# Score passes of a graph attention kernel: five of six as two matmuls of 256 columns

## The diff under test

In each slot the first score pass (high by high, chunk 0) stays one matmul of 512 columns and opens the accumulation for the whole bank. Each of the other five becomes two matmuls, one for each half of 256 columns, one right after the other with the same weights. `three_passes` is no longer called for the scores, but still for everything else.

```diff
-                for cc in range(C):
-                    block_keys = slice(j * KEYS, (j + 1) * KEYS)
-                    last = three_passes(ps[:, S_BANK + j % S_BANKS, :], mt_hi[par][:, cc, :],
-                                        mt_lo[par][:, cc, :], kt_hi[:, cc, block_keys],
-                                        kt_lo[:, cc, block_keys], cc == 0, cc == C - 1)
+                bank = S_BANK + j % S_BANKS
+                pe.matmul(ps[:, bank, :], mt_hi[par][:, 0, :], kt_hi[:, 0, j * KEYS:(j + 1) * KEYS],
+                          start=True, stop=False, skip_group_check=True)
+                passes = ((mt_hi, kt_lo, 0), (mt_lo, kt_hi, 0), (mt_hi, kt_hi, 1), (mt_hi, kt_lo, 1),
+                          (mt_lo, kt_hi, 1))
+                for w, m, cc in passes:
+                    for h in range(KEYS // D):
+                        cols = slice(j * KEYS + h * D, j * KEYS + (h + 1) * D)
+                        last = pe.matmul(ps[:, bank, h * D:(h + 1) * D], w[par][:, cc, :], m[:, cc, cols],
+                                         start=False, stop=(w is mt_lo and cc == C - 1),
+                                         skip_group_check=True)
                 last.then_inc(s_ready, 1)
```

## The program it belongs to

```python
lQ = masked_x @ Wlq;  lK = x @ Wlk;  lV = x @ Wlv + blv       # 4096 x 256 each
gQ = masked_x @ Wgq;  gK = x_bar @ Wgk;  gV = x_bar @ Wgv + bgv
es = masked_x @ Wes;  eV = masked_x @ Wev + bev
local_scores = lQ @ lK.T * scale
local_scores = jnp.where(adj_matrix, local_scores, -1e9)
max_score = max(max(local_scores, axis=1), global_scores, es)
le, ge, ee = exp(... - max_score)
denom = sum(le) + ge + ee
res = le / denom @ lV + ge / denom * gV + ee / denom * eV
x_recon = jnp.maximum(res, masked_x)
return _layernorm(x + x_recon)
```

## Where the time went without the edit

| | before |
|---|---|
| median of 3 runs | 810.85 us (810.45 to 811.66) |
| the profiled execution's own time | 811.36 us |
| its span in the trace | 809.6 us |
| TensorE matmul busy | 797.9 us (99%), 5214 matmuls |
| TensorE weight load busy | 721.2 us (89%), 5214 loads |
| VectorE busy | 646.7 us (80%) |
| ScalarE busy | 339.0 us (42%) |
| GpSimd busy | 252.5 us (31%) |
| chain that ended last: share of TensorE | 95% |

### Its profile

The page is one execution under the profiler, slowest core; times in us unless marked ns, Lnnn a source line. Parts: engine busy times, 40 slices in busy tenths (PEclk is TensorE's granted clock), DMA queues, the critical chain, the costliest instruction groups (busy, mean ns, idle before and its releaser), DMA issues.

```text
span 809.6 us, 16990 instructions
## 1 busy us (share of the span) xinstructions
PE 797.9 (99%) x5214; PEld 721.2 (89%) x5214; DVE 646.7 (80%) x1382; ACT 339.0 (42%) x594; POOL 252.5 (31%) x295
## 2 busy tenths in 40 slices
PE   8999999999999999999999999999999999999997
PEld 7898899999999999999999999999999999999986
DVE  3778778888887878888887878888887878888876
ACT  2451533444444433444444433444444434444442
POOL 0003223333323333333323333332323333333321
PEclk9999999999999999999999999999999999999999
DMA  7212588687878898787888888787888888787863
GB/s 221 85 52 53 176 242 247 213 232 225 231 225 219 237 249 241 221 234 215 227 228 219 239 245 239 225 231 212 230 232 215 243 244 238 225 227 223 248 168 90
DMA packets 153685, 171.37 MB, mean 212 GB/s; under 512 B 46912, under 2 KB 129472, under 8 KB 153664
## 3 DMA queue, kind: packets, MB, share of 16 engines
q1 hardware_dynamic: 153664, 171.11, 75.1%
HBM read 101.32 MB, written 69.73 MB: 211 GB/s over the span
## 4 chain that ended last, share of the span: by engine, by line
PE 95%; DVE 3%; issue 1%; ACT 1%; POOL 0%; POOLq 0%; DVEq 0%; ACTq 0%
PE ps L502 31%; PE ps L503 31%; PE ps L504 31%; PE ps L524 1%; DVE turned L934 1%; DVE v_sum L820 0%; PE ps L516 0%; DVE score L903 0%; PE ps L618 0%; ACT val L692 0%; PE ps L591 0%; ACT score L727 0%; DVE pt_lo L941 0%; ACT xs_hi L687 0%; PE ps L510 0%
## 5 line engine op out<-in xcount | busy, mean ns | idle before, releaser
L442 POOL TENSOR_SCALAR score<-adj_in 128x1024 f32<-128x1024 uint8 x128 | 135.5, 1058 | 510.2 <-DVE pt_lo L941 407.2
L738 ACT ACTIVATE pt_hi<-score 128x512 fp32r<-128x512 f32 x250 | 157.7, 631 | 321.2 <-PE ps L504 313.4
L502 PE MATMUL ps<-val,pt_hi 128*128 128x256 f32 x1024 | 285.5, 279 | 1.2 <-DVE pt_lo L941 0.9
L503 PE MATMUL ps<-val,pt_hi 128*128 128x256 f32 x1024 | 282.9, 276 | 0.0
L504 PE MATMUL ps<-val,pt_lo 128*128 128x256 f32 x1024 | 282.8, 276 | 0.0
L903 DVE CUSTOM_DVE_ANT_0 score<-ps,score 128x512 f32<-128x512 f32 x256 | 173.8, 680 | 86.0 <-PE ps L504 83.2
L502 PEld LDWEIGHTS ps<-val,pt_hi 128*128 128x128 f32 x1024 | 192.3, 188 | 13.6 <-DVE pt_lo L941 3.2
L503 PEld LDWEIGHTS ps<-val,pt_hi 128*128 128x128 f32 x1024 | 192.4, 188 | 11.4
L504 PE MATMUL ps<-kt_hi,mt_lo 128*128 128x512 f32 x512 | 202.4, 395 | 0.0
L503 PE MATMUL ps<-kt_lo,mt_hi 128*128 128x512 f32 x512 | 202.4, 395 | 0.0
L502 PE MATMUL ps<-kt_hi,mt_hi 128*128 128x512 f32 x512 | 201.7, 394 | 0.2 <-DVE mt_lo L784 0.2
(11 more groups left out here) (98 smaller groups left out, 582.3 us busy)
## 6 DMA issues: line engine op xcount, KB each, us to landing
spare<-turned SPq DMA_DIRECT2D x125, 512.0 KB, 4.2
score<-spare SPq DMA_DIRECT2D x500, 128.0 KB, 3.8
adj_in<-in_adj_dram SPq DMA_DIRECT2D x64, 256.0 KB, 3.5
x_in<-in_x_dram SPq DMA_DIRECT2D x8, 512.0 KB, 3.8
m_in<-in_L_gnn_masked_x_dram SPq DMA_DIRECT2D x64, 64.0 KB, 2.9
fin_in<-in_L_gnn_masked_x_dram SPq DMA_DIRECT2D x32, 128.0 KB, 2.3
fin_in<-in_x_dram SPq DMA_DIRECT2D x32, 128.0 KB, 4.6
out_dram<-y SPq DMA_DIRECT2D x32, 128.0 KB, 3.1
```

The costliest lines, as they stand in the source:

```text
L442: gp.tensor_scalar(score[par][:, cols], adj_in[:, cols], -1.0, MASKED, ALU.add, ALU.mult).then_inc(bias_ready, 1)
L502: pe.matmul(o, w_hi, m_hi, start=start, stop=False, skip_group_check=True)
L503: pe.matmul(o, w_hi, m_lo, start=False, stop=False, skip_group_check=True)
L738: act.activation(by_squares(pt_hi[g % 2][:]), transposed(i, par, g, by_tensor_engine(i, par, g)), ACT.Copy).then_inc(pt_hi_ready, 1)
```

## Measured

New time over old: 1.0157, so slower.

| | before | after |
|---|---|---|
| median | 811.16 us (810.45 to 811.66, 4 runs) | 824.14 us (823.44 to 824.55, 4 runs) |
| ratio after to before | | 1.0157 (95% interval 1.0144 to 1.0169) |
| span of the profiled execution | 809.6 us | 822.7 us |
| TensorE matmuls, weight loads | 5214, 5214 | 6494, 6494 |
| a steady slot (with no self term) | 2.760 us | 2.827 us |

The account below looks back on a forecast made before the run. The prediction took TensorE to bound the kernel: 5 x 256 x 0.0057 = 7.3 us saved by split score passes, nothing given back, so 810.85 becomes 803.6 us, with a range from 801.0 to 807.6 us.

Parts of the forecast that it names:

- TensorE bounds the kernel, and a slot's cost is the kernel's: Steady stretch, 400 to 500 us: TensorE busy all 100 us, VectorE 82, DMA share 0.83; a slot's TensorE cost is the kernel's.
- Two passes of 256 cost 0.0057 us less than one of 512: Score passes: five splits in each of 256 slots save 0.0057 us each, 7.3 us in all.
- The pitch of the value passes carries over to the split ones, since they load weights just as often: Split score passes: 0.1138 us per 256 columns, as in value passes; weight loads should hide, as there every 0.114 us.
- Nothing else changes: Columns, weights, accumulation order and waits stay; VectorE and transfers fill about 1% more of a slot, nothing given back.
- The strongest way to the other side: a surcharge of the mt weights and their operands, 816.2 us: Split score passes at the self passes' price: 0.2367 us each, 0.0042 more than now; slower by over 0.2%: 0.07.
- The range, 801.0 to 807.6 us, and 0.07 for slower: Whole kernel: range around the predicted 803.6 us; 0.07 is the chance of slower by over 0.2%.

## Afterwards

### Why the prediction was wrong

The main cause: TensorE has two pitches for the same 256-column float32r matmul with its weight load, 113.3 and 117.8 ns from start to start at the same granted clock of 1.00. The stream keeps the one it is in, and rows of 512-column passes can change it. In the kernel before, rows of six whole passes kept the fast one. The changed slot has a single whole pass, and in all 33 slots where it started in the fast pitch it ended it; only the slot right behind the self term is fast, one of eight. So the value passes, whose instructions are unchanged, went from 1.365 to 1.413 us a slot in seven of eight slots, and make about three quarters of the loss (0.327 of 0.433 us a tile). The proof is in two kernels with the same ten score matmuls a slot: with the two whole passes side by side 805.0 us, with two split ones between them 825.9 us.

- **TensorE bounds the kernel, and a slot's cost is the kernel's.** Right. It was busy all of the 100 us looked at, before and after, and a tile that became 0.433 us longer gives 32 x 0.433 = 13.9 us, against 13.1 us between the spans.
- **Two passes of 256 cost 0.0057 us less than one of 512.** Right as a price at the fast pitch only, and right by luck. The prediction's own two prices, 0.2325 and 0.2275 us, differ by 0.0050, which would have given 6.4 us less and 804.4 us; no working stands behind the 0.0057. To the nanosecond it is 232.5 - 2 x 113.33 = 5.8 ns. With four passes split and the fast pitch kept, the kernel took 805.0 us against 811.7, 6.7 us less; 4 x 256 x 0.0057 gives 5.8. At the slow pitch two halves cost 2 x 117.8 = 235.6 ns, more than the 232.5 ns of a whole pass.
- **The pitch of the value passes carries over to the split ones, since they load weights just as often.** This is the step that failed. The value passes had 0.1138 us behind a row of six whole passes that had started fast, and the prediction took it for the price of a 256-column pass anywhere. It is the price in one state, and the change removed the row that kept that state. How often weights are loaded does not decide: with only the last pass split, 19 loads a slot, every second slot is slow and the kernel takes 817.3 us; with 22 loads, the two whole passes side by side, it takes 805.0. With all six passes split, 24 loads a slot, eight slots in a row ran at 113.3 ns and the steady ones at 117.8.
- **Nothing else changes.** Wrong by the largest term: the untouched value passes of a slow slot pay 0.048 us more. The prediction priced only the five passes that the diff names.
- **The strongest way to the other side: a surcharge of the mt weights and their operands, 816.2 us.** The direction was the one that came, the mechanism not, and the loss was more than twice as large. Split passes with mt weights ran at 113.3 ns in the kernel of 805.0 us, but for the first half behind the whole ones, and value passes without them at 117.8 ns after the change. The 0.1183 us of the self passes, which hinted at it, is a mean of pitches that swing: the six self passes of 258 columns follow at 114, 120, 115, 121, 120 and 118 ns before the change.
- **The range, 801.0 to 807.6 us, and 0.07 for slower.** The range covers little more than the rounding of the starts, since 0.0033 and 0.0067 us a pass give 806.6 and 802.3 us, and the 0.07 had only the surcharge behind it. That two whole passes in a row had 226 and 236 ns in the kernel before, a spread of 10 ns for one instruction at one clock, stood in its trace to the nanosecond, and said that the price of a pass depends on what ran ahead. So did three slots early in that trace, where the value passes took 1.41 us.

By the Trainium skill, TensorE: Matmul & The Clock Gate, section Back-to-back issue gap, the spacing in a stream of pairs of load and matmul is set by both, and an isolated gap at the full clock is N / 2.4 + 2.5 ns; an estimate by that formula is 109.2 ns for 256 columns and 215.8 for 512. The traces here fit the first half as far as they go: the pitch goes with the time from a load to its matmul, 110 or 115 ns. The passes here stand in a stream, and the formula is below all that they show, 113.3 or 117.8 ns and 226 to 236 ns; the measurement decides.

### What to carry to other kernels

Where TensorE never idles, read the pitch of one and the same instruction in several places, to the nanosecond, before it is used as a price: if it has two levels, the order of the neighbours is a cost of its own, and a local edit can shift all that follows. After such an edit look first at the passes that were not touched. Here splitting four of six passes and leaving the first two whole together gained 0.9%, splitting five lost 1.6%, and neither is foretold by counting matmuls. Such a gain hangs on the state that the stream happens to be in: look through the whole trace, not one steady stretch, before it is counted on.

### What the runs showed of the hardware

- Two pitches of a stream of 256-column float32r matmuls, each with a weight load: 113.3 and 117.8 ns, at a granted clock of 1.00. With all score passes split, 24 pairs a slot, the same kernel held the slow one through its steady stretch (23.33 us for 8 slots and a self term) and, early on, the fast one through 8 slots (22.48 us).
- A whole pass of 512 columns had 226 ns as the first one behind a fast stream and 231 to 236 behind a slow one; 226 is twice 113. In a row that starts fast the next ones alternate between about 236 and 231 ns. Rows of three and five turned the state over, those of three not across the self term; two and six kept the fast one; six kept the slow one too, in the kernel before, and two turned it fast in the one slot where that was met. A lone one ended the fast pitch each time.
- Six passes of 258 columns can lead out of the slow pitch: behind them a whole pass took 234 ns in the changed kernel, and the slot ran fast. With all score passes split the steady slots behind them stayed slow, and once they led out of the fast pitch, so this is no sure way either way.
- Open: what holds the two levels apart, and what makes a lone whole pass end fast behind the self passes. A row of four whole passes wasn't run.
